# Expert layers: the slots' rows transposed by DMA in two float16 parts instead of by TensorE

## What was changed

The rows of a slot are split into a high and a low float16 part before the transpose (`xs_hi` by ScalarE, `xs_lo` by VectorE), and SyncE issues a transposing DMA for each part and each of the five slot tiles, ten of 128 x 256 per expert, straight into `xT_hi` and `xT_lo`. TensorE's transposes and the two copies out of PSUM go. The next expert's first two slots are normalized ahead of the first row addition, and the low parts of w1 come behind the third and fourth. In the routing, the parts of w1 for the first expert of a layer are made before the slot table, the second half of the counts is issued before the slot table, and VectorE takes three of four tiles of `lane_hot` instead of two. Fillers of TensorE (`keep_warm`) change in number and operand.

```diff
-        WARM_ROUTED, WARM_X1, WARM_TAIL = [18, 18], [24, 9], [7, 8, 18, 9]
+        WARM_ROUTED, WARM_SLOTS, WARM_X1, WARM_TAIL = [12, 12], 14, [24, 9], [7, 8, 18, 9]
 # SyncE
+            def slots_T(n, first, last):
+                for s in range(first, last):
+                    sp.wait_ge(s_xlo, NS * n + s + 1)
+                    for x_rows_part, x_T_part in ((xs_hi, xT_hi), (xs_lo, xT_lo)):
+                        sp.dma_start(x_T_part[:, :, s * P:(s + 1) * P], x_rows_part[:, s, :],
+                                     transpose=True).then_inc(s_xtp, 16)
+            def expert_traffic(n):
+                e = n % E
+                if e + 2 < E:
+                    load_w2(n + 2, (n + 2) // 2, n + 2)
+                if e + 1 < E:
+                    sp.wait_ge(s_h, FM * (n + 1))
+                    slots_T(n + 1, 0, NS)
+                if e + 3 < E:
+                    load_w1(n + 3, (n + 3) // 2, n + 3)
...
-            steps(sp, 2, 2, E, E, load_weights)
+            load_w1(2, 1, 2)
+            for n in range(E):
+                expert_traffic(n)
 # ScalarE
-            def slots_T(n, h, r):
...
+            def slots_high(n, h, r, i):
...
+                for s in range(lo, hi):
+                    nc.scalar.activation(xs_hi[:, s, :], at[:, s, 0:D], ACT.Identity, scale=at[:, s, RSTD:RSTD + 1],
+                                         bias=at[:, s, SHIFT:SHIFT + 1]).then_inc(s_xhi, 1)
 # TensorE
             first_back(1)
+            first_counts(1)
...
-            slot_table(0, 0, NT // 2)
-            first_counts(1)
-            slot_table(0, NT // 2, NT)
+            slot_table(0, 0, NT)
             def hidden(n, h, r):
-                pe.wait_ge(s_xlo, 3 * n + 3)
+                pe.wait_ge(s_xtp, 32 * NS * (n + 1))
                 pe.wait_ge(s_w1lo, KD * (n + 1))
...
                 for s in range(2, NS):
                     pe.wait_ge(s_yb, NS * n + s - 1)
-                    if s == NS - 2 and r % E != E - 1:
-                        slots_T(n + 1, h, r + 1, 0, 1)
-                    elif s == NS - 1 and r % E != E - 1:
-                        slots_T(n + 1, h, r + 1, 1, (NS + 1) // 2)
...
             keep_warm(5, WARM_ROUTED[0])
-            slots_T(0, 0, 0, 0, (NS + 1) // 2)
             gate_table(0)
+            keep_warm(5, WARM_SLOTS)
 # VectorE
+            def slots_low(n, h, r, i):
+                if r >= 1 and i == 0:
+                    dve.wait_ge(s_xtp, 32 * NS * n)
+                for s in range(*SLOT_PIECES[i]):
+                    dve.wait_ge(s_xs, NS * n + s + 1)
+                    dve.wait_ge(s_xhi, NS * n + s + 1)
+                    nc.vector.tensor_tensor(xs_lo[:, s, :], xs[:, s, :], xs_hi[:, s, :],
+                                            ALU.subtract).then_inc(s_xlo, 1)
...
                 if more:
-                    w1_low(n + 1, hn, r + 1, 0)
+                    slots_norm(n + 1, hn, r + 1, 0)
+                    slots_low(n + 1, hn, r + 1, 0)
...
                 slot_add(n, h, r, 0)
                 slot_add(n, h, r, 1)
                 if more:
-                    for i in range(2):
-                        slots_norm(n + 1, hn, r + 1, i)
-                    w1_low(n + 1, hn, r + 1, 1)
+                    slots_norm(n + 1, hn, r + 1, 1)
+                    slots_low(n + 1, hn, r + 1, 1)
                 slot_add(n, h, r, 2)
                 if more:
-                    slots_T_low(n + 1, hn, r + 1, 0, 1)
+                    w1_low(n + 1, hn, r + 1, 0)
                 slot_add(n, h, r, 3)
                 if more:
-                    slots_T_low(n + 1, hn, r + 1, 1, (NS + 1) // 2)
+                    w1_low(n + 1, hn, r + 1, 1)
                 slot_add(n, h, r, 4)
```

More of the change, by code:

```diff
@@ L168, in macaron_kernel @@
         f_experts = [r_xn_both[0:NBAT // 2 * E, g * SEQ:(g + 1) * SEQ] for g in range(2)]
-        a_xT_hi = sb("a_xT_hi", [P, KD, SEQ], F16)
-        a_xT_lo = sb("a_xT_lo", [P, KD, SEQ], F16)
+        a_xT_both = sb("a_xT_both", [P, 2, KD, SEQ], F16)
+        a_xT_hi, a_xT_lo = (a_xT_both[:, i, :, :] for i in range(2))
+        xs_hi = r_xn_both[:, 2 * CAP:2 * CAP + NS * D // 2].bitcast(F16).rearrange("p (s d) -> p s d", s=NS)
+        xs_lo = a_xT_both[:, :, :, :].rearrange("p i k t -> p (i k t)")[:, 0:NS * D].rearrange(
+            "p (s d) -> p s d", s=NS)
         assert FM * CAP >= (2 * KD + 3 * KD) * SEQ
@@ L197, in macaron_kernel @@
                     for v in (a_xn[:, :, :].rearrange("p j d -> p (j d)"), b2_sb[:, :, :].rearrange("p e d -> p (e d)"))]
-        lane_away = halves(xs[:, :, :].rearrange("p s d -> p (s d)"))[:, 0:4 * NJ * P].rearrange(
-            "p (i j q) -> p i j q", i=4, j=NJ)
+        lane_away = halves(xs[:, :, :].rearrange("p s d -> p (s d)"))[:, 0:2 * NJ * P].rearrange(
+            "p (i j q) -> p i j q", i=2, j=NJ)
         gate_hot = [halves(x1[i][:, :, :].rearrange("p j d -> p (j d)"))[:, 0:NT * E * NS].rearrange(
@@ L469, in _ @@
             load_w2(0, 0, 0)
-            for i, (lo, hi) in enumerate(SLOT_PIECES):
-                sp.wait_ge(s_xe[i][0], 16 * (hi - lo))
+            slots_T(0, 0, NS)
             load_w1(1, 0, 1)
@@ L528, in _ @@
             sp.wait_ge(s_gate_hot, 4)
+            slots_T(E, 0, NS)
             sp.dma_start(b2_sb[:, :, :].rearrange("p e d -> p (e d)"),
                          b2.rearrange("(a e) d -> a (e d)", a=1).to_broadcast([P, E * D])).then_inc(s_b2load, 16)
-            steps(sp, E + 2, E + 2, 2 * E, 2 * E, load_weights)
+            load_w1(E + 2, E // 2 + 1, E + 2)
+            for n in range(E, 2 * E):
+                expert_traffic(n)
             for q in s_keep:
@@ L694, in first_lane, with w1_high @@
                 act.wait_ge(s_fstep, F_STEPS * (g + 1))
[L695 to L702, removed]
+                for j in range(NJ):
+                    ins = nc.scalar.activation(lane_away[:, g, j, :], lane[:, :], ACT.Abs, scale=-1.0,
+                                               bias=f_row(g, 4)[:, HB - 1, j:j + 1])
+                ins.then_inc(s_lane_part, 1)
+                act.wait_ge(s_lane_part, g + 1)
+                nc.scalar.activation(lane_hot[g * HB + HB - 1], lane_away[:, g, :, :], ACT.Relu,
+                                     scale=-1.0, bias=ones[:, 0:1]).then_inc(s_lane_act, 1)
+            def w1_high(n, h, r, first=0, last=KD):
+                act.wait_ge(s_w1[r % 2], 16 * (h + 1))
+                if r >= 1:
+                    act.wait_ge(s_h, FM * n)
+                for k in range(first, last):
+                    nc.scalar.activation(w1_hi[:, k, :], w1_sb[r % 2][:, k, :], ACT.Copy,
+                                         scale=W_SCALE).then_inc(s_w1hi, 1)
             act.wait_ge(s_const, N_CONST)
@@ L710, in _ @@
                 first_copy(n)
+                if n > HB + 1:
+                    w1_high(0, 0, 0, n - HB - 2, n - HB - 1)
+            first_lane(0)
             first_experts(1)
             first_exp(0)
-            first_lane(0)
             act.wait_ge(s_bias_pe, 1)
@@ L743, in route_exp @@
                                      scale=1.0 / W_SCALE).then_inc(s_rex, 1)
-            def slots_T(n, h, r):
[L746 to L759, removed]
+            def slots_high(n, h, r, i):
+                at = xe[r % 2]
+                lo, hi = SLOT_PIECES[i]
+                act.wait_ge(s_xe[i][r % 2], 16 * (hi - lo) * (h + 1))
+                if r >= 1 and i == 0:
+                    act.wait_ge(s_xtp, 32 * NS * n)
+                for s in range(lo, hi):
+                    nc.scalar.activation(xs_hi[:, s, :], at[:, s, 0:D], ACT.Identity, scale=at[:, s, RSTD:RSTD + 1],
+                                         bias=at[:, s, SHIFT:SHIFT + 1]).then_inc(s_xhi, 1)
             def relu(n, h, r):
@@ L777, in expert @@
                 if r % E != E - 1:
[L778 to L782, removed]
+                    hn = h if r % 2 == 0 else h + 1
+                    for i in range(2):
+                        slots_high(n + 1, hn, r + 1, i)
+                    w1_high(n + 1, hn, r + 1)
+            for i in range(2):
+                slots_high(0, 0, 0, i)
             steps(act, 0, 2, E - 2, E, expert)
@@ L837, in attend @@
                                              scale=1.0 / (W_SCALE * R_SCALE)).then_inc(s_f, 1)
+                if r == NBAT:
+                    w1_high(E, E // 2, E)
                 if late:
@@ L851, in _ @@
             steps(act, 0, 3, NBAT - 1, NBAT + 2, attend)
-            w1_high(E, E // 2, E)
-            slots_T(E, E // 2, E)
+            for i in range(2):
+                slots_high(E, E // 2, E, i)
             steps(act, E, E, 2 * E - 2, 2 * E, expert)
@@ L862, in product, with keep_warm @@
                 return mm
-            def keep_warm(bank, products):
+            def keep_warm(bank, products, of=w1_hi[:, 0, :]):
                 for _ in range(products):
```

(77 more changed lines are left out.)

## What the kernel has to compute

```python
def ffn(x, wg, w1, b1, w2, b2):          # T = 4096, capacity = 1.25 * T / 8 = 640
    tokens = x.reshape(-1, 256)
    combine, dispatch = top1_gate(tokens, wg, capacity)
    dispatched = einsum('sec,sm->ecm', dispatch, tokens)
    h = relu(einsum('ecm,emf->ecf', dispatched, w1) + b1[:, None, :])
    expert_out = einsum('ecf,efm->ecm', h, w2) + b2[:, None, :]
    return einsum('sec,ecm->sm', combine, expert_out).reshape(x.shape)

x = x + 0.5 * ffn(layernorm(x), ...)
x = x + attention(layernorm(x), ...)
x = x + 0.5 * ffn(layernorm(x), ...)
```

## Where the time went without the edit

| | us |
|---|---|
| median of 3 runs | 749.6 (749.35 to 750.23) |
| the profiled execution's own time | 752.51 |
| its span in the trace | 750.8 |
| TensorE (PE) busy | 703.6 (94%) |
| VectorE (DVE) busy | 511.5 (68%) |
| ScalarE (ACT) busy | 379.3 (51%) |
| GpSimd (POOL) busy | 303.9 (40%) |
| mean busy share of the DMA queue of SyncE | 25.1% |

### Profiler output for the unedited kernel

One profiled execution on the slowest core, in us unless ns is written; L12 is line 12 of the kernel. 1 busy time (PEld: TensorE's weight loads), 2 busy tenths in 40 slices (PEclk: granted clock), 3 DMA queues, 4 the chain that ended last, 5 costly groups with the idle time before them and its releaser, 6 DMA issues.

```text
span 750.8 us, 15334 instructions
## 1 busy us (share of the span) xinstructions
PE 703.6 (94%) x5773; PEld 542.6 (72%) x5773; DVE 511.5 (68%) x1146; ACT 379.3 (51%) x593; POOL 303.9 (40%) x264
## 2 busy tenths in 40 slices
PE   6849999999999997999999999976999999999995
PEld 3326887887887883777778777843788778878874
DVE  7664777776686654569777976657567676766862
ACT  2435366457357433465656555421743753664560
POOL 5235376567567521010011000034164765765642
PEclk9968999999999999999999999996999999999998
DMA  9919842433331008021022101111415124322000
GB/s 305 259 29 365 286 140 89 155 101 98 133 101 38 29 29 278 31 86 58 29 86 84 56 29 57 58 56 50 150 57 169 57 87 146 98 91 91 9 2 0
DMA packets 52127, 76.45 MB, mean 102 GB/s; under 512 B 6174, under 2 KB 44388, under 8 KB 51752
## 3 DMA queue, kind: packets, MB, share of 16 engines
q1 hardware_dynamic: 44392, 62.25, 25.1%
q0 software_dynamic: 7680, 13.46, 5.7%
HBM read 60.16 MB, written 27.33 MB: 117 GB/s over the span
## 4 chain that ended last, share of the span: by engine, by line
PE 84%; DVE 6%; ACT 3%; issue 3%; DMA 2%; POOL 1%; POOLq 0%; SPq 0%; DVEq 0%; ACTq 0%
PE ps L1028 28%; PE ps L1039 19%; PE ps L861 17%; PE ps L1044 9%; PE ps L1009 2%; PE ps L1120 2%; PE ps L889 2%; PE ps L880 1%; PE ps L1149 1%; DMA xe<-tok,slot_id 1%; DVE r_st L1346 1%; ACT r_xn_both L727 1%; ACT xs L697 1%; PE ps L1092 1%; PE ps L963 1%
## 5 line engine op out<-in xcount | busy, mean ns | idle before, releaser
L1522 DVE TENSOR_TENSOR arena<-r_xn_both,arena 128x640 f16<-128x640 f32 x128 | 117.3, 919 | 82.6 <-ACT r_xn_both L770 77.0
L770 ACT ACTIVATE arena<-ps,b_cols 128x640 f16<-128x640 f32 x128 | 101.6, 793 | 76.4 <-PE ps L1028 52.0
L601 POOL DMA_INDIRECT xe<-tok,slot_id x80 | 102.7, 1284 | 54.1 <-issue 54.1
L1028 PE MATMUL ps<-xT_hi,w_hi 128*128 128x320 f16 x512 | 111.9, 300 | 0.0
L1028 PE MATMUL ps<-xT_lo,w_hi 128*128 128x320 f16 x512 | 111.9, 300 | 0.0
L1028 PE MATMUL ps<-xT_hi,w_lo 128*128 128x320 f16 x512 | 111.7, 300 | 0.0
L770 ACT ACTIVATE r_xn_both<-ps,b_cols 128x640 f32<-128x640 f32 x128 | 100.8, 787 | 0.0
L610 POOL TENSOR_SCALAR w_hi<-w_sb 128x1024 f16<-128x1024 f32 x32 | 88.8, 2806 | 0.3
L749 ACT CAST xT_hi<-ps 128x512 f16<-128x512 f32 (+1 forms) x48 | 23.1, 516 | 126.3 <-PE ps L1009 126.3
L1039 PE MATMUL ps<-w_hi,arena 128*128 128x256 f16 x640 | 80.4, 273 | 0.0
L1039 PE MATMUL ps<-w_lo,arena 128*128 128x256 f16 x640 | 80.3, 273 | 0.0
(11 more groups left out here) (221 smaller groups left out, 1282.4 us busy)
## 6 DMA issues: line engine op xcount, KB each, us to landing
w_sb<-in_L_ffn_w_dram SPq DMA_DIRECT2D x32, 1024.0 KB, 5.8
tok<-rows_first SPq DMA_DIRECT2D x2, 2064.0 KB, 11.2
tok<-rows SPq DMA_DIRECT2D x8, 516.0 KB, 3.2
rows_first<-in_L_attn_x_dram SPq DMA_DIRECT2D x8, 512.0 KB, 8.0
out_dram<-rows SPq DMA_DIRECT2D x8, 512.0 KB, 3.0
x<-x_rows SPq DMA_DIRECT2D x7, 512.0 KB, 3.9
b_sb<-in_L_ffn_b_dram SPq DMA_DIRECT2D x2, 1024.0 KB, 7.1
xe<-tok,slot_id POOLq DMA_INDIRECT x80, 4.5
```

The lines of the kernel that those rows point to most:

```text
L601: pool.indirect_dma_start(xe[n % 2][:, s, :], None, tok[ph], bass.IndirectOffsetOnAxis(ap=slot_id[:, e * NS + s:e * NS + s + 1], axis=0), ...
L770: nc.scalar.activation(dst.rearrange("p (a t) -> p a t", a=2), ps[:, b:b + 2, 0:HALF], ACT.Relu, scale=H_SCALE / W_SCALE, bias=b1_cols[:, ...
L1028: mm = nc.tensor.matmul(ps[:, b + a, 0:HALF], w_part[:, k, m * P:(m + 1) * P], x_part[:, k, a * HALF:(a + 1) * HALF], start=(k == 0 and i ...
L1522: nc.vector.tensor_tensor(hT_lo[:, m, :], h_full[:, m % 2, :], hT_hi[:, m, :], ALU.subtract).then_inc(s_hlo, 1)
```

## A guess before measuring

The prediction took TensorE to bound the expert stages: 749.6 - 15.4 us of transposes, with 0 for routing, gave 734.2, rounded up to 735 us for some lateness. Range 728 to 780 us; faster 0.60, same 0.04, slower 0.36.

## On the chip

The edit cost 16.2% of the run time.

The kernel with the change takes 872.34 us (median; 869.55 to 875.31) against 749.76 us before: a ratio of 1.162, 95% interval 1.158 to 1.165. It is 122.6 us slower. The profiled execution took 872.80 us, its span is 871.1 us.

What follows compares the result with a forecast made beforehand.

Steps and rivals of the forecast that it cites:

- TensorE sets the time, and its transposes cost 1.10 us per expert: Expert stages: gapless matmuls on TensorE; removing slot transposes for 14 of 16 experts saves 14 x 1.10 = 15.4 us.
- VectorE has the low parts ready before TensorE needs them: Before the next `hidden`: VectorE normalizes the last three slots from about 164.3, low parts written by 166.5 us.
- the estimate of before: Expert stages: low parts done by 166.5 us, next `hidden` able to start at about 170.7 without transposes.
- If each transfer costs SyncE what a plain issue did, 0.37 us, the last pair is issued by 167.3, with 3.4 us left to land; I expect them to fit: SyncE's ten transfers before the next `hidden`: first four out before the last three slots are ready; no wait expected.
- The strongest way to the other side: 1.2 us per transfer, one behind another, 772 us: Ten transfers from 161.4 end near 173.4, 2.7 us after TensorE is ready, for 14 experts; slower overall given 0.36.
- The routing gives 0 us, within 3 us either way: Ahead of a layer's first expert: earlier slot table helps, but transfers replace transposes and copies; counted 0 us.
- the expected 15 us: Expert stages: saving from taking slot transposes off TensorE, 14 x 1.10 = 15.4 us.

## Review

### Why the prediction was wrong

The kernel became slower, 872.3 us instead of 749.8, where 735 us had been forecast. The main cause of the 122.6 us: an issue of a transposing transfer occupies SyncE for 1.25 us, 1.29 us from one to the next, and each expert needs ten of them, one after another, before its first product (`hidden`) can start on TensorE. In one expert read from the trace they begin at 198.44 us and end at 212.56 us, and the data is in place at 213.93 us; TensorE is done with the expert before at 208.04 us. That is 5.89 us of waiting where before there was none. Over the 14 experts that follow another one in their layer the waits come to 81.9 us, and the matmuls behind them, at half the clock, to another 33.9 us. With each transfer cut into two of half the size the kernel took 1065 us, at 1.28 us per issue; with five transfers per expert instead of ten it took 769 to 776 us; with the transposes put back on TensorE and the new routing kept (but for its fillers), it took 748.7 us.

Point by point:

- "TensorE sets the time, and its transposes cost 1.10 us per expert": this held. The second product of an expert (`expert_out`) now runs to its end without a break. With five transfers per expert, the one step from expert to expert without a wait took 26.36 us instead of 27.25; with the wait of the changed kernel filled by products that compute nothing, a step less their 5.2 us was 26.2 us. The saving was paid for many times over.
- "VectorE has the low parts ready before TensorE needs them": this held. They were ready at 203.61 us, 4.4 us ahead of the end of `expert_out`; the estimate of before left 4.2 us. The prediction has three of the five slots normalized behind the second row addition in the kernel before; its trace has all five there (164.24 to 166.06 us, the addition from 163.84), which changes nothing in this step.
- "If each transfer costs SyncE what a plain issue did, 0.37 us, the last pair is issued by 167.3, with 3.4 us left to land; I expect them to fit": this step failed. The trace before had no transposing transfer, and the price of a plain issue was taken for it. It measured 1.25 us, 3.4 times as much, so the ten are not made in the shadow of the rest but take 14.1 us and end 4.5 us after TensorE is ready.
- "The strongest way to the other side: 1.2 us per transfer, one behind another, 772 us": the mechanism was the one that came true, and its price per transfer was near the measured 1.25 us, but no row of the trace before gives it: it was a supposition that came out, in part by luck, and not a reading. Its wait was too small, 2.7 us instead of 5.9 us in the expert read and 5.1 us in the mean of 13 experts: the landing behind the last issue (1.4 us) was missing, and the ten issues took 14.1 us instead of 12, as each was 0.09 us dearer and one took 2.58 us.
- What that case left out altogether is the clock. Behind the wait the granted clock was 0.50 (1.2 GHz), and 16 matmuls ran at it: 2.1 us in the expert read, 2.4 us in the mean. With products that compute nothing put into the wait, and the ten issues still 13.1 us long in the expert read, the kernel took 840.5 us, 31.8 us less.
- "The routing gives 0 us, within 3 us either way": with the transposes back on TensorE the routing gave about 1.5 us, within the stated 3 us, but in the whole change the first expert of the first layer started 5.7 us later than before, where ten issues stand between the gathers and `hidden`. With the transposes back on TensorE it started 3.7 us earlier, so the transfers cost about 9 us more there than the transposes and copies that they replaced.
- Not thought of: the second expert waited 15.3 us. Its ten issues stand in SyncE's program behind the loads of the weights and a copy of 4 MB. The low parts of its first two slots were written from 85.40 to 86.16 us, but the first issue came at 90.03 us and took 5.84 us; what stretched it is not shown, and no run moved these issues.

With five issues instead of ten (the low parts not transferred) the kernel was still 3.2% slower than before, and a step from expert to expert was in the mean as long as before. Small waits, none above 1.73 us, used up most of the 1.1 us saved; in the one followed back, the gathers, normalizing, the last issues and 1.15 us of landing behind them stood last. Whether a cheaper issue alone would have brought the expected 15 us is not shown.

The Trainium skill, on the page "VectorE: DVE Perf Modes", section "The three transpose paths", lists 1309 ns for a DMA transpose of 128 x 128 in bf16. The 1.28 us from one issue to the next measured here for 128 x 128 in float16 is within 3% of it, and the time is the same for 128 x 256. By the page's figure ten transfers come to 13.1 us, an estimate; the tens measured took 12.8 to 17.9 us. The Trainium skill, on the page "Advanced Engine Details and Errata", section "X-Bar Transpose (TRN2)", says that "TRN2 transpose DMAs are as fast as regular DMAs"; that does not show in this stream: 64 KB (128 x 256 x 2 bytes) every 1.29 us is 51 GB/s, while a plain load of 1024 KB landed 5.4 us after its issue, some 190 GB/s. The sizes differ, so the runs show it for transfers of this size, one after another, and for these the measurement decides.

### What to carry to other kernels

An operation that no row of the profile shows has no known price: before it is put on the chain that feeds the busiest engine, count its instructions times a pessimistic issue time on their one queue, and add the landing of the last. A wait of TensorE is not only as long as it looks, since the matmuls behind it may run at half the clock; if the wait can't be removed, idle products in it are worth trying. Transfers that TensorE waits for are better not put behind a long row of bulk loads in one program: the one expert whose transfers stood there waited 15.3 us, the others that follow another one 4.5 to 5.9 us, though no run tried the other order.

### What the runs showed of the hardware

- The issue of a DMA transpose between two SBUF tiles in float16 took 1.25 us of SyncE at 128 x 128 and at 128 x 256, with single ones stretched to as much as 5.84 us; a plain issue of 1024 KB took 0.37 us before the change, and 0.58 us right behind ten transposing ones after it.
- From the end of the last issue to the start of the matmul that needed the data it was 1.2 to 2.9 us in the changed kernel, 1.37 us in the expert read.
- After 5.9 us without a matmul the granted clock was 0.50 (1.2 GHz) for 4.3 us; with 24 products of 512 columns in the same gap it stayed at 1.00 (2.4 GHz).
